# States of a batch in one full-width matmul, or in four pieces of 32 columns

**Profiler page.** The page is one execution under the profiler, slowest core; times in us unless marked ns, Lnnn a source line. Parts: engine busy times, 40 slices in busy tenths (PEclk is TensorE's granted clock), DMA queues, the critical chain, the costliest instruction groups (busy, mean ns, idle before and its releaser), DMA issues. The chain is left out here.

```text
span 156.7 us, 4099 instructions
## 1 busy us (share of the span) xinstructions
PE 132.6 (85%) x1379; PEld 96.2 (61%) x1379; DVE 133.1 (85%) x511; ACT 82.6 (53%) x159; POOL 63.5 (41%) x129
## 2 busy tenths in 40 slices
PE   0383684499989869999999999979999999999991
PEld 0262583345665547547568676846877877778771
DVE  4699999678589995799989999999999997797773
ACT  3268297477022334465889913695893343754330
POOL 8329226398798478656933405408200000000000
PEclk9998576559999995599999999999999999999997
DMA  5999265021021001100000000000200020002002
GB/s 152 288 275 211 58 177 146 13 49 31 13 42 39 0 10 40 29 11 0 4 0 2 4 0 0 4 0 4 68 1 0 6 67 0 0 2 71 0 0 67
DMA packets 13284, 7.38 MB, mean 47 GB/s; under 512 B 1696, under 2 KB 12976, under 8 KB 13264
## 3 DMA queue, kind: packets, MB, share of 16 engines
q1 hardware_dynamic: 12816, 6.83, 17.7%
q10 hardware_dynamic: 448, 0.30, 0.6%
HBM read 4.83 MB, written 1.05 MB: 38 GB/s over the span
## 5 line engine op out<-in xcount | busy, mean ns | idle before, releaser
L1486 DVE SCALAR_TENSOR_TENSOR xs<-bank,comb,xs 128x128 f32<-128x128 f32 x128 | 35.9, 343 | 5.5 <-PE bank L1001 5.4
L1001 PEld LDWEIGHTS bank<-w,hh 128*128 128x128 f32 x280 | 35.5, 191 | 6.4 <-issue 1.6
L1001 PE MATMUL bank<-w,hh 128*128 128x128 f32 x280 | 37.3, 278 | 0.6 <-DVE xs L1486 0.4
L982 PE MATMUL bank<-xnT,w 128*128 128x512 f16 x120 | 31.5, 379 | 0.9 <-DVE hh L1467 0.9
L645 ACT ACTIVATE hh<-bank 128x512 f32<-128x512 f32 x36 | 21.0, 595 | 19.5 <-PE bank L982 19.3
L945 PEld LDWEIGHTS bank<-vx,ct 64*64 64x64 f32 x512 | 17.0, 140 | 5.1 <-issue 4.1
L945 PE MATMUL bank<-vx,ct 64*64 64x17 f32 x512 | 18.5, 212 | 0.3 <-ACT dd L598 0.2
L982 PEld LDWEIGHTS bank<-xnT,w 128*128 128x128 f16 x120 | 11.3, 98 | 8.2 <-issue 1.7
L401 POOL TENSOR_TENSOR kw<-vx,tok 128x128 f32<-128x128 f32 x32 | 12.7, 427 | 6.0 <-DVE tok L1312 3.4
L904 PE MATMUL bank<-qblk,kT 128*64 128x512 f16 x96 | 13.4, 385 | 1.6 <-DVE ct L1322 1.5
L598 ACT ACTIVATE dd<-bank 128x512 f32<-128x512 f32 x16 | 9.3, 595 | 8.5 <-PE bank L888 8.5
(11 more groups left out here) (135 smaller groups left out, 235.3 us busy)
## 6 DMA issues: line engine op xcount, KB each, us to landing
xs<-in_x SPq DMA_DIRECT2D x4, 256.0 KB, 5.6
cx<-in_ctx SPq DMA_DIRECT2D x4, 256.0 KB, 5.9
qblk<-qT SPq DMA_DIRECT2D x32, 32.0 KB, 2.0
w<-in_w SPq DMA_DIRECT2D x2, 512.0 KB, 4.5
mr<-in_mr SPq DMA_DIRECT2D x2, 384.0 KB, 7.1
out<-xs SPq DMA_DIRECT2D x3, 256.0 KB, 2.3
gl<-in_gl SPq DMA_DIRECT2D x1, 384.0 KB, 5.2
mr<-pm SPq DMA_DIRECT2D x12, 8.0 KB, 1.9
```

The costliest lines, as they stand in the source:

```text
L982: ins = pe.matmul(pH[e % 2][:, :], w12[:, u, e], xnT2[:, f % 2, v], start=(i == 0), stop=(i == 2))
L1001: ins = pe.matmul(pO[n % 2][:, t * P:(t + 1) * P], hh[:, e, t * P:(t + 1) * P], w2[:, e], start=True, stop=True)
L1486: ins = V.scalar_tensor_tensor(ob[:, a], src[:, t * P:(t + 1) * P], comb[:, f % 2, t, e:e + 1], (ob if e else x2)[:, a], ALU.mult, ALU.add)
```

**Timings so far.**

| what | value |
|---|---|
| time, median of 3 runs | 158.09 us (157.93 to 159.73) |
| span of the profiled execution | 156.7 us |
| mean granted TensorE clock | 0.918 |
| TensorE matmuls busy | 132.6 us, 85% |
| VectorE busy | 133.1 us, 85% |
| ScalarE, GpSimd busy | 82.6 us, 63.5 us |
| matmuls of states, 408 columns (L916) | 16 records, 9.1 us |
| matmuls of states, 136 columns (L918) | 16 records, 3.7 us |

**Task.**

```python
Ctilde = jnp.einsum('bhid,bhjd->bhij', qh, kh) * D / TAU        # D = exp(decay), causal
maxit = jnp.maximum(jnp.abs(jnp.sum(Ctilde, axis=-1, keepdims=True)), jnp.exp(-max_d))
Htilde = jnp.einsum('bhij,bhjd->bhid', Ctilde, vh) / (maxit + 1e-06)
```

**Change tried.**

`ctx` is split by columns into four pieces of 32 (two heads). Each piece is multiplied with the values of its own two heads alone, 34 columns for each chunk, and lands on its own 32 partitions of `pC`. `masked_states` reads each partition's 102 columns four times, once for each pair of heads, and writes the same `cst` as before with the same mask.

```diff
+CG = 32
+HG = CG // HD
+GW = HG * VW
...
-                pe.matmul(pC[:, 0:3 * HW], cx[:, b * TPB], kw[:, k, 0:3].rearrange("p n h v -> p (n h v)"),
-                          start=True, stop=False)
-                pe.matmul(pC[:, 2 * HW:3 * HW], cx[:, b * TPB + 1], kw[:, k, 3].rearrange("p h v -> p (h v)"),
-                          start=False, stop=True).then_inc(state_done, 1)
+                for i in range(D // CG):
+                    pe.matmul(pC[i * CG:(i + 1) * CG, 0:3 * GW], cx[:, b * TPB, i * CG:(i + 1) * CG],
+                              kw[:, k, 0:3, i * HG:(i + 1) * HG].rearrange("p n h v -> p n (h v)"),
+                              start=True, stop=False)
+                for i in range(D // CG):
+                    ins = pe.matmul(pC[i * CG:(i + 1) * CG, 2 * GW:3 * GW], cx[:, b * TPB + 1, i * CG:(i + 1) * CG],
+                                    kw[:, k, 3, i * HG:(i + 1) * HG].rearrange("p h v -> p (h v)"),
+                                    start=False, stop=True)
+                ins.then_inc(state_done, 1)
...
-                V.tensor_tensor(cst[:, b % 2].rearrange("p n h v -> p n (h v)"),
-                                pC[:, 0:3 * HW].rearrange("p (n m) -> p n m", n=3),
-                                mask.rearrange("p (o m) -> p o m", o=1).to_broadcast([P, 3, HW]),
+                V.tensor_tensor(cst[:, b % 2].rearrange("p n h v -> p n i (h v)", i=D // CG),
+                                pC[:, 0:3 * GW].rearrange("p (n o m) -> p n o m", n=3, o=1)
+                                .to_broadcast([P, 3, D // CG, GW]),
+                                mask.rearrange("p (o i m) -> p o i m", o=1, i=D // CG)
+                                .to_broadcast([P, 3, D // CG, GW]),
                                 ALU.mult).then_inc(cst_ready, 1)
```

More of the change, by code:

```diff
@@ L1329, in masked_states @@
                     dve.wait_ge(inter_done, b - 1)
-                V.tensor_tensor(cst[:, b % 2].rearrange("p n h v -> p n (h v)"),
-                                pC[:, 0:3 * HW].rearrange("p (n m) -> p n m", n=3),
-                                mask.rearrange("p (o m) -> p o m", o=1).to_broadcast([P, 3, HW]),
+                V.tensor_tensor(cst[:, b % 2].rearrange("p n (i h) v -> p n i (h v)", i=D // CG),
+                                pC[:, 0:3 * GW].rearrange("p (n o m) -> p n o m", n=3, o=1)
+                                .to_broadcast([P, 3, D // CG, GW]),
+                                mask.rearrange("p (o i m) -> p o i m", o=1, i=D // CG)
+                                .to_broadcast([P, 3, D // CG, GW]),
                                 ALU.mult).then_inc(cst_ready, 1)
```

**Outcome.** The kernel now needs 3.6% more time.

The kernel with the change took 163.69 us (median of 5 runs, 163.01 to 165.72), the kernel before 157.93 us (156.93 to 159.73) beside it. The ratio is 1.036, with a 95% interval of 1.0313 to 1.0406: slower, by about 5.8 us.

What follows compares the result with a forecast made beforehand. It took TensorE and VectorE alternating through the attention stage as the bound. Eight savings of 0.34 us make 2.7 us, of which 1.2 us reach the end: 156.9 us, within 154.7 to 159.3.

Steps and rivals of the forecast that it cites:

- The step that failed: At the eight states: 0.34 us saved each, 2.7 us, somewhat more at half clock, of which 1.2 us reach the end.
- The bound: Attention stage, 30 to 100 us: TensorE and VectorE alternate; VectorE waited 1.9 us for the state, 1.4 us for the scores.
- The size of the saving: TensorE's state matmuls: four pieces take 0.49 us, the short ones 0.28 us, so 0.77 us per state in place of 1.11.
- the matmuls of two halves: Evidence for overlap on TensorE: six records of 136 columns took 0.68 us, where one after the other they would take 0.96.
- VectorE's masking: VectorE's multiplication of 408 elements at the state: stays at 577 ns, since as many are written.
- The rival for slower: At the states: pieces don't overlap, 1.62 us, 0.5 us more per state, kernel 161.5 us; slower by over 2% had chance 0.07.

**Why the prediction was wrong.**

**The main cause.** The kernel is slower because the granted TensorE clock stayed at half from 36 to 64 us, where it had risen to full at about 35 us before; the pieces set this off by shortening TensorE's work at the states (the products of a batch's `ctx` with its decayed values), batch 0's above all. The number that shows it: with all pieces kept, and two unused matmuls added behind each state so that it occupies TensorE about as long as before, the kernel took 158.1 us, ratio 1.0024 (0.999 to 1.0059), against 1.036 for the change alone. At half clock, the work from `inter` of batch 0 (the queries times its state) to the state of batch 2 took 18.67 us in place of 12.07. The mean granted clock of the five runs of the change was 0.851 to 0.864, of the kernel before 0.913 to 0.956 (beside the experiments), and with the matmuls added behind each state 0.918 to 0.956.

**The step that failed** is the one that carried durations over: 0.34 us saved at each of eight states, of which 1.2 us were to reach the end, with the clock of the kernel before read as given ("somewhat more where the clock is at half"). The clock was not given; in these runs it followed what TensorE did, and the change altered that just ahead of a rise. With the state of batch 0 alone put back to full width, the kernel took 159.1 us (ratio 1.0083); with batch 0 alone in pieces, the ratio was 1.0247. So the state of one batch carries most of the loss, which no price per state can give.

**The bound**, TensorE and VectorE alternating, was read rightly as far as it went: VectorE's wait for the state (1.9 us in all) did fall, to at most 0.1 us. It was of no use, because the wait for the scores rose from 1.4 to 6.7 us at half clock.

**The size of the saving** was mis-sized, on the safe side. I read from the matmuls of two halves that the two records of a piece follow each other before the next piece starts, and estimated 0.77 us for a state at full clock in place of 1.11. It took 0.38 us: eight records of 102 columns go in 0.20 us, where by 0.86 ns a column they would take 0.70 one after the other. The pieces overlap nearly in full. The Trainium skill says in "TensorEngine Tiling (Array Packing)", section "Key Properties", that different tiles can load weights and multiply in parallel; the trace agrees, with these 0.20 us.

**VectorE's masking** at 577 ns was rightly left out of the sum; it measured 574 ns.

**The rival for slower** was pieces that don't overlap, at 161.5 us (3.4 us more; eight states at 0.5 us add some 4 us, and no reason for the difference stood beside it). The kernel was slower, but not by that: the pieces overlapped, and the cause wasn't among the ways named.

**The range**, 154.7 to 159.3 us, was too narrow by 4.4 us, and 0.07 for slower was too little for a kernel whose clock line shows two levels within the stretch that the change acts on.

**The clock and the work.** With less TensorE work at the states, the rise came 29 us later. The Trainium skill says in "TensorE: Matmul & The Clock Gate", section "What's actually happening", that the default is the throttled clock and that activity releases it. The trace agrees in the direction. It differs where "activity" is read as the records' busy time: TensorE's records leave no idle time from 34.80 to 64 us, and the clock was 0.50 throughout.

**Open.** Two things changed at the state of batch 0 at once: 1.5 us less of matmuls, and a wait of 0.40 us for VectorE that opened behind it. Every run that brought the clock back at 35 to 38 us had both put right, so at batch 0 they aren't told apart. At batch 1 the traces speak for the work: without any idle time from about 35 us on, its state at full width (2.11 us, with batch 0 alone in pieces) was followed by full clock at 41.5 us, and its state in pieces (0.61 us) was not until 64 us. That is one trace of each.

What a stretch at half clock costs isn't shown either. Summed over windows of 2 us from 28 to 112 us, the traces have some 14 us at half for the kernel before, 44 for the change, and 13.5 with matmuls added behind every state. But the kernel with batch 0 alone at full width and the one with batch 0 alone in pieces have about 23.5 us each, and ratios of 1.0083 and 1.0247. Nor was it shown what the pieces would gain at an unchanged clock.

**What to carry to other kernels.**

Before counting TensorE time as saved, look at the granted clock across the stretch that is changed. Where it rises just behind the work that you shorten, durations before and after the change aren't on the same clock, and 1.5 us saved at one state can cost more than it gives: with batch 0 alone in pieces, the kernel lost 3.9 us. A cheap test is to add matmuls that nobody reads in place of the time that was saved: if the kernel gets faster with more work, the clock is the first suspect, and its row in the profile shows whether it is the cause.

**What the runs showed of the hardware.**

- The clock stayed at half for some 28 us (36 to 64 us) in which TensorE's records show no idle time; a busy row is thus no evidence that a rise is near. With batch 0 alone in pieces, the state of batch 1 took 2.11 us in place of 0.61, and the rise came at 41.5 us.
- Two matmuls on 32 columns of ctx, 1.79 us at half clock, placed behind batch 0's pieces, were followed by full clock from about 35 us (159.55 us); two full-width ones, 2.08 us, placed ahead of the gates' matmuls at 28.6 us, were not (164.95 us). With the second, the wait of 0.40 us behind the state was left; with the first it was gone. Where the work stands, or which wait it closes, mattered more here than how wide it is.
- Four pieces of 32 columns of the weights, fp32, two records each, ran 102 moving columns in 0.20 us at full clock (0.34 at half) from the first start to the next group's start, against 0.79 us at full clock for two records of 408 at full width.
